# One unit of distance between maker and user in the first part of an adjacency and expert kernel

**Profile.** The page is one execution under the profiler, slowest core; times in us unless marked ns, Lnnn a source line. Parts: engine busy times, 40 slices in busy tenths (PEclk is TensorE's granted clock), DMA queues, the critical chain, the costliest instruction groups (busy, mean ns, idle before and its releaser), DMA issues.

```text
span 2440.7 us, 33136 instructions
## 1 busy us (share of the span) xinstructions
PE 2307.6 (95%) x10204; PEld 1858.2 (76%) x10204; DVE 1669.5 (68%) x2858; ACT 1365.3 (56%) x1982; POOL 308.0 (13%) x332
## 2 busy tenths in 40 slices
PE   5999999999999999999999999999999999999998
PEld 4777777777777777777777777777877878878877
DVE  6655555565555555555655555546999999999997
ACT  4666656666666666666666666655443434434443
POOL 3111111111111111111111111100111111111011
PEclk7999999999999999999999999999999999999999
DMA  3222222222222222222222222235666766766665
GB/s 112 113 100 111 95 97 100 112 107 99 95 103 112 95 111 95 103 103 103 112 95 95 112 99 108 93 115 184 222 230 212 237 219 221 233 216 230 225 222 181
DMA packets 125344, 343.08 MB, mean 141 GB/s; under 512 B 11482, under 2 KB 51586, under 8 KB 125314
## 3 DMA queue, kind: packets, MB, share of 16 engines
q1 hardware_dynamic: 124018, 342.04, 39.5%
q10 hardware_dynamic: 1296, 0.66, 0.1%
HBM read 174.88 MB, written 167.77 MB: 140 GB/s over the span
## 4 chain that ended last, share of the span: by engine, by line
PE 76%; DVE 12%; issue 6%; ACT 4%; DMA 1%; ACTq 0%; POOL 0%; DVEq 0%; SPq 0%; POOLq 0%
PE bank L949 24%; PE bank L942 23%; PE bank L944 23%; DVE h2l L862 4%; PE bank L934 3%; DVE bank L748 2%; DVE mix L733 1%; PE bank L916 1%; ACT h2h L647 1%; DVE mix L741 1%; ACT x_buf L552 1%; ACT mix L571 1%; DMA z2d<-z_scratch 1%; DVE h1h L772 1%; PE bank L926 1%
## 5 line engine op out<-in xcount | busy, mean ns | idle before, releaser
L508 ACT ACTIVATE z<-bank,bn_shift,bn_scale 128x512 f32<-128x512 f32 x1024 | 788.7, 777 | 581.1 <-PE bank L949 578.5
L772 DVE CAST h1h<-z 128x1024 fp32r<-128x1024 f32 x256 | 177.7, 694 | 671.4 <-PE bank L949 669.5
L647 ACT ACTIVATE h2h<-z2d 128x1024 fp32r<-128x1024 f32 x256 | 271.1, 1059 | 394.5 <-PE bank L949 381.3
L942 PE MATMUL bank<-h1h,w_hi 128*128 128x512 f32 x1024 | 417.7, 408 | 0.0
L944 PE MATMUL bank<-h1h,w_lo 128*128 128x512 f32 x1024 | 405.5, 396 | 0.0
L942 PE MATMUL bank<-h2h,w_hi 128*128 128x512 f32 x1024 | 402.8, 393 | 2.6 <-ACT h2h L647 2.6
L942 PE MATMUL bank<-xh,w_hi 128*128 128x512 f32 x1024 | 403.2, 394 | 0.7 <-ACT xh L532 0.7
L944 PE MATMUL bank<-xh,w_lo 128*128 128x512 f32 x1024 | 402.9, 393 | 0.0
L944 PE MATMUL bank<-h2h,w_lo 128*128 128x512 f32 x1024 | 400.1, 391 | 0.0
L862 DVE TENSOR_TENSOR h2l<-z2d,h2h 128x1024 fp32r<-128x1024 f32 x256 | 356.4, 1392 | 54.5 <-ACT h2h L647 54.5
L854 DVE TENSOR_TENSOR z2d<-z2d,w_bcast 128x1024 f32<-128x1024 f32 x256 | 333.9, 1305 | 2.2 <-DMA z2d<-z_scratch 2.1
(11 more groups left out here) (92 smaller groups left out, 1922.5 us busy)
## 6 DMA issues: line engine op xcount, KB each, us to landing
z_scratch<-z SPq DMA_DIRECT2D x256, 512.0 KB, 2.6
z2d<-z_scratch SPq DMA_DIRECT2D x256, 512.0 KB, 4.1
x_ring<-in_x_dram SPq DMA_DIRECT2D x32, 512.0 KB, 4.2
x_scratch<-x_ring SPq DMA_DIRECT2D x32, 512.0 KB, 3.4
x_in<-x_scratch SPq DMA_DIRECT2D x32, 512.0 KB, 5.2
out_dram<-x_in SPq DMA_DIRECT2D x32, 512.0 KB, 4.8
w_raw<-in_L_ffn_W_dram SPq DMA_DIRECT2D x16, 256.0 KB, 2.8
w_raw<-in_L_ffn_Wo_dram SPq DMA_DIRECT2D x8, 256.0 KB, 3.3
```

The source lines that it names most:

```text
L508: return nc.scalar.activation(z, bank[:, b, :], ACT.Relu, bias=bn_shift[:, layer, i:i + 1], scale=bn_scale[:, layer, i:i + 1])
L647: nc.scalar.activation(h2h[:, e % 2, :], z2d[:, e % ZRING, :], ACT.Copy).then_inc(s_h2h, 1)
L772: nc.vector.tensor_copy(h1h[:, par], z1[:, par]).then_inc(s_h1h, 1)
L942: nc.tensor.matmul(dst, w_at(w_hi, n, e, c, h), hi[:, rows], start=(first and c == 0), stop=False)
```

**Starting point.**

| | us |
|---|---|
| time, median of 3 runs | 2443.61 (2440.81 to 2444.55) |
| profiled execution, its own time | 2442.46 |
| span of its profile | 2440.7 |
| PE busy | 2307.6 (95%) |
| DVE busy | 1669.5 (68%) |
| ACT busy | 1365.3 (56%) |
| POOL busy | 308.0 (13%) |

**Computes.**

```python
def gnn(h, adj, edge_bias, gate_weight, bias_gate, out_edge_bias, out_gate_weight, out_bias_gate, loop_gate):
    origin = jnp.where(adj <= 0, adj, 1.0)
    h_in = einsum('mn,bnd->bmd', origin * adj, h)
    msg_in = (h_in + edge_bias) * sigmoid(h @ gate_weight + bias_gate)
    h_out = einsum('mn,bnd->bmd', origin.T * adj, h)
    msg_out = (h_out + out_edge_bias) * sigmoid(h @ out_gate_weight + out_bias_gate)
    return relu(msg_in + msg_out + h * sigmoid(h @ loop_gate))

def ffn(x, Wr, br, W1, b1, g1, be1, m1, v1, W2, b2, g2, be2, m2, v2, Wo, bo):
    w = softmax(mean(x, axis=0) @ Wr + br)
    h = relu(bn(einsum('bfd,edh->bfeh', x, W1) + b1))      # bn: g * (h - m) * rsqrt(v + 1e-3) + be
    h = relu(bn(einsum('bfeh,ehk->bfek', h, W2) + b2))
    y = einsum('bfeh,ehd->bfed', h, Wo) + bo
    return einsum('bfed,fe->bfd', y, w)

x = x + gnn(layernorm(x), adj, ...)
x = x + ffn(layernorm(x), ...)
```

**Change tried.** The step of the mixing matrix (sigmoid of the gates, three gated sums) moves from unit 7 to unit 6 of the slot before its use. The gate logits, three each in units 3 to 6, move to units 2 to 5. The messages move from unit 1 to unit 2, behind the copy of the turned matrix in unit 0. The turning of x2 and its high copy move from unit 5 to unit 6, where the low half was already made. The constants of the batch norm are turned and their reciprocal root taken in slot -1 in place of slot 0, and their thirteen small loads are asked for ahead of the first weights. No arithmetic is changed.

```diff
--- before.py
+++ after.py
@@ -283,6 +283,7 @@
                 (1, 2): (11,), (1, 3): (12,), (1, 4): (13,), (1, 5): (14,), (1, 6): (15,)}
         W_LO = {(-1, 2): (0, 1), (-1, 7): (2, 3), (0, 1): (4, 5, 6), (0, 3): (7, 8), (1, 0): (9,), (1, 1): (10,),
                 (1, 2): (11,), (1, 3): (12,), (1, 4): (13,), (1, 5): (14,), (1, 6): (15,)}
+        GATES = {2: (0, 2), 3: (3, 5), 4: (6, 8), 5: (9, 11)}
         for u in range(E):
             W_HI[NQ, u] = W_LO[NQ, u] = (NW + u,)
 
@@ -323,11 +324,6 @@
 
             sp.dma_start(adj_sb[:], adj).then_inc(s_adj_in, 16)
             load_x(0, 0)
-            load_w(0)
-            load_w(1)
-            load_x(1, 1)
-            load_w(2)
-            load_w(3)
             late = [
                 (bn_rows[:, layer, i, :], a.rearrange("e (c p) -> (e c) p", p=P))
                 for layer, arrays in enumerate(((g1, be1, m1, v1, b1), (g2, be2, m2, v2, b2)))
@@ -340,6 +336,11 @@
             assert len(late) == N_LATE
             for dst, src in late:
                 sp.dma_start(dst, src).then_inc(s_late, 16)
+            load_w(0)
+            load_w(1)
+            load_x(1, 1)
+            load_w(2)
+            load_w(3)
 
             def slot(s, par):
                 u0 = (s - 1) * E
@@ -459,10 +460,10 @@
             def slot(s, par):
                 if some(s + 1, NQ):
                     rsqrt_x(s + 1, 1 - par)
+                if at(s, -1):
+                    bn_rsqrt()
                 if some(s, NQ):
                     rsqrt_x1(s, par)
-                if at(s, 0):
-                    bn_rsqrt()
                 if some(s, NQ):
                     sum_x2(s)
 
@@ -601,7 +602,7 @@
                         relu1(u0 + u, u)
                     if u == 0 and some(s, NQ):
                         copy_mixT(s)
-                    if u == 5 and some(s, NQ):
+                    if u == 6 and some(s, NQ):
                         x_hi(s, par, 0)
                         x_hi(s, par, 1)
                     if u == 3 and at(s, NQ):
@@ -618,7 +619,7 @@
                         norm1(s + 1, 1 - par, u - 2)
                     if u == 4 and some(s, NQ):
                         norm2(s, par)
-                    if u == 7 and some(s + 1, NQ):
+                    if u == 6 and some(s + 1, NQ):
                         sigmoid(s + 1, 1 - par)
                         mix_in(s + 1, 1 - par)
                     for m in weights_due(W_HI, s, u):
@@ -709,15 +710,15 @@
                     ins = nc.vector.bn_aggr(dst[:, q, :], bn6[:, which, q, :])
                 ins.then_inc(s_mv[which], 1)
 
-            def gate_logits(s, par, q):
-
-                dve.wait_ge(s_h, s * 2 + (q // 2 + 1))
-                if q == 0 and some(s - 2):
+            def gate_logits(s, par, first, last):
+
+                dve.wait_ge(s_h, s * 2 + (last // NG // 2 + 1))
+                if first == 0 and some(s - 2):
                     dve.wait_ge(s_gate, s - 1)
-                elif q == 0 and at(s, 0):
+                elif first == 0 and at(s, 0):
                     dve.wait_ge(s_const, 16 * N_CONST)
-                for g in range(NG):
-                    n = q * NG + g
+                for n in range(first, last + 1):
+                    q, g = divmod(n, NG)
                     if some(s - 1) or n >= 2:
                         dve.wait_ge(s_prod, s * (Q * NG) + (n - 1))
                     nc.vector.tensor_tensor_reduce(
@@ -796,20 +797,20 @@
                         make_x1(s, par)
                         dve.wait_ge(s_x1, s + 1)
                         stats(1, x_ring[:, par], s)
-                    if u in (3, 4, 5, 6) and some(s + 1, NQ):
-                        gate_logits(s + 1, 1 - par, u - 3)
-                    if u == 5 and at(s, 0):
+                    if u in GATES and some(s + 1, NQ):
+                        gate_logits(s + 1, 1 - par, *GATES[u])
+                    if u == 5 and at(s, -1):
+                        bn_first()
+                    if u == 2 and at(s, 0):
                         bn_second()
                     if u == 6 and some(s, NQ):
                         x_lo(s, par, 0)
                         x_lo(s, par, 1)
                     for m in weights_due(W_LO, s, u):
                         weight_lo(m)
-                    if u == 7 and some(s + 1, NQ):
+                    if u == 6 and some(s + 1, NQ):
                         mix_out(s + 1, 1 - par)
                         mix_loop(s + 1, 1 - par)
-                    if u == 3 and at(s, 0):
-                        bn_first()
                     if at(s, NQ):
                         softmax(u)
 
@@ -1011,11 +1012,11 @@
                         layer1(s - 1, 1 - par, u, u0 + u)
                     if u == 0 and some(s, NQ):
                         mix_transposes(s)
-                    if u == 1 and some(s, NQ):
+                    if u == 2 and some(s, NQ):
                         messages(s, par)
-                    if u == 2 and at(s, 0):
+                    if u == 0 and at(s, -1):
                         bn_transposes()
-                    if u == 5 and some(s, NQ):
+                    if u == 6 and some(s, NQ):
                         if at(s, 0):
                             pe.wait_ge(s_setup, 4)
                         x_transposes(s, 0)
```

**Forecast.** TensorE was taken to set the first part's pace. 2443.6 less 88 us of waits and 3 us at the start gave 2352.6, said as 2353 us; the range allowed 20 us of left-over waits and some clock gain.

**Effect.**

| | before | after |
|---|---|---|
| time, median | 2442.86 us | 2313.59 us |
| span of the profiled execution | 2440.7 us | 2313.3 us |
| PE busy | 2307.6 us (95%) | 2271.6 us (98%) |
| span less PE busy | 133.1 us | 41.7 us |

The idle time of TensorE fell by 91.4 us, about what was forecast (91 us in all), and its busy time by 36.0 us, though it executes the same 10204 matmuls.

What follows compares the result with a forecast made beforehand.

Steps and rivals of the forecast that it cites:

- Which waits vanish, and which stays: TensorE's steady waits for matrix (58.4 us) and messages (29.7 us) vanish, 88 us together; the first slot's 11.60 us stays.
- The price of a wait: TensorE's steady slots: removing the waits gains their listed lengths, 58.4 us for the matrix and 29.7 us for the messages.
- The clock: TensorE from 600 to 800 us: granted clock 0.99 might become whole, some unsized gain allowed in the range.
- The start: Start-up: first matrix 1 to 2 us late, but 5.70 us of bn_rstd and followers leave xl's way; net 3 us gained.
- The way to the other side: VectorE's late splits make layer 2 wait 3.5 us in 31 slots, giving back 108 us, about 2461 us; held unlikely.

**Why the time fell by 129 us, and the forecast said 91.**

The main cause is that TensorE, which sets the pace of the first part, no longer stops in a steady slot. Before, it stopped twice in each of about 30 slots: 1.95 us ahead of turning the mixing matrix, and 0.96 us ahead of the messages; now it has no idle time in 29 slots on end. Those 29 slots are 119.8 us shorter. With the mixing matrix alone put back in its old unit the kernel took 2405.6 us in place of 2313.6; with the messages alone put back, 2350.0; with the turning of x2 alone, 2321.8; with the batch norm constants alone, 2317.2. The four losses are 92.0, 36.4, 8.3 and 3.6 us, together 140 where the whole change gave 129. They add up to more because the matrix put back alone brought the low clock in 21 slots of 29, where the kernel before had it in 8: 13 x 1.57 = 20 us too much. Against that, the changed kernel waits 5.2 us in its second part for the low halves h2l, and the four others 0.9 to 3.4 us. Behind the last turning those four are 1 to 3 us shorter, though nothing was changed there, and their losses look that much smaller.

- **Which waits vanish, and which stays: right.** The forecast let the steady waits for the matrix (58.4 us) and the waits for the messages (29.7 us) vanish, and kept the first slot's 11.6 us. After the change one wait of 10.5 us and one of 1.8 us are left. TensorE's idle time fell by 91.4 us, against 88 + 3 forecast.
- **The price of a wait: wrong, and this is the step that failed.** The forecast took a wait's listed length for its cost (58.4 and 29.7 us) and so left TensorE's busy time as it was. That busy time fell by 36.0 us at the same number of matmuls. Two terms were missing.
  - **Draining and refilling.** A turning began 2.54 us after the pair of matmuls before it, and now 0.46 us: 2.08 us for a listed 1.91. Leaving out the slots with low clock, a slot was 3.70 us longer before (50.73 against 47.03 us on average), while its two waits list 2.91. The other 0.8 us are 0.2 to 0.3 at each of the three breaks of the stream, the third being the turning of x2, and 0.08 us of idle time there that no wait lists. Over 29 slots these 0.8 us are 23 us. Put back alone, the three breaks lengthened a slot without low clock by 2.18, 1.21 and 0.32 us, together the 3.7. The Trainium skill (TensorE: Matmul & The Clock Gate, Step-by-step: what each phase is for) says that in a stream one matmul's drain hides under the next one's fill, and an isolated one cannot hide it. The trace agrees: 0.17 us of the last matmul ahead of a turning lies bare before the wait.
  - **The clock.** After 8 of the 29 waits for the matrix the granted clock fell from 1.00 to 0.50, which is 1.2 GHz in place of 2.4, for between 3 and 4 us; the slot then took 1.57 us longer: 12.6 us. The forecast had seen the 0.99 of the steady stretch and gave it only a mention in the range, with no term in the sum. That the pause is what brings it is shown by a kernel with the matrix in its old unit and useless matmuls in the pause: 2376.7 us with the clock at 1.00 in all steady slots, against 2405.6 us and 0.97 with the pause left empty. The same page of the Trainium skill (HAM oscillation — how this bites in real kernels) tells of a kernel whose longer waits for data brought the low clock back each time. Here gaps of 1.9 to 2.0 us were enough in some slots, and gaps of 0.96 us in none.
- **The turning of x2: not priced.** The forecast said nothing of it; TensorE stood idle there for only 0.08 us a slot. Put back alone it cost 8.3 us, and 9.2 us over the 29 slots, which is part of the 23 us above.
- **The start: near in size, one term missing.** The forecast set a first matrix 1 to 2 us late, from the weight splits among the first gates, against shorter work behind it, and took 3 us net. The first matrix was turned at 23.51 us against 23.57, so it was not late after all. The price of the splits was there: with the mixing matrix alone put back it was turned at 22.51 us, 1.0 us sooner. But with the weights asked for later, the outgoing edge bias landed 4.0 us after it was asked for in place of 6.8, and the first gates, which had waited for it until 14.56 us, began at 13.38 us. With the constants and the order of the loads put back they waited until 16.26 us, and the first matrix was turned at 26.47 us. Behind it the delayed statistics cost what the forecast named (the wait for x_buf grew from 6.8 to 9.5 us), the wait of 4.5 us for xl went, and the second turning came 2.3 us sooner (47.50 us against 49.75).
- **The way to the other side did not occur.** The forecast feared that VectorE's splits would come late for layer 2, 3.5 us in every slot. In the window from 600 to 800 us TensorE is busy for all 200 us, VectorE for 125.7.

Added up from the traces: 29 slots x 3.70 = 107.3 us and 8 x 1.57 = 12.6 us are the 119.8 us of the steady part; 2.3 us came in up to the second turning, 3.9 us in the slot behind it (41.88 us against 45.80), and 1.4 us behind the last turning. The sum is 127.4 us, as is the difference of the spans. Open stays why waits of the same length are followed by the low clock in 8 slots of one kernel and 21 of another. In both, each low stretch of these slots began within 1.4 us behind the start of a turning, in the kernel before in every third or fourth slot.

**What to carry to other kernels.**

Price a wait of TensorE by how much later the matmuls behind it start, compared with their step in an unbroken stream, and not by the listed idle time: here two waits listed at 2.91 us cost 3.4 us a slot, with a third, hardly listed break 3.7 us, and 4.1 us with the low clock spread over all slots. One more unit of distance between the maker and the user was worth more than its listed wait at all three places, also at the one that shows only 0.08 us of idle time (0.32 us a slot). A granted clock just under 1.00 over a long stretch is worth a look in windows of 2 us: it may be short stretches at half rate right behind a pause.

**What the runs showed of the hardware.**

- A pause of 1.9 to 2.0 us in a dense stream was followed by 3 to 4 us at half clock (1.2 GHz) in 8 of 29 slots of one kernel and in 21 of 29 of another, 1.57 us lost each time. A pause of 0.96 us was never followed by it, in 31 slots of each of two kernels.
- Work that nobody reads, put into the pause of 1.9 to 2.0 us, took 29 us off a kernel of 2406 us, and no steady slot showed the half clock any more.
- A break of the stream cost 0.2 to 0.3 us beyond its idle time: 2.18 us a slot for 1.95 us listed, 1.21 for 0.96, 0.32 for 0.08.
- The steady slots alternate in length in every kernel (46.72 and 47.34 us in the changed one). What makes the difference of 0.6 us was not looked into.
